# First attention with negated scores and a running minimum, and the inverse root moved behind the group's subtraction

## The edit

The query weights and bias are scaled by `-SCALE0` in place of `SCALE0`, and the four loaded blocks of bias are negated by VectorE ahead of the first row maximum, so the sum of score and bias is the negative. VectorE then takes a minimum. The exponentials use `scale=-1.0`, and the fourth head's takes the minimum itself as its bias, so that ScalarE waits for VectorE (`max_ok`) and not for GpSimd (`neg_ok`). GpSimd's negation of maxima is gone; it still subtracts. GpSimd masks all four bias blocks before its first subtraction, where blocks 2 and 3 came behind the first and second. In the loop, `inverse_std` comes after `subtract_max` of the same step, where it came before it.

```diff
         def exponent(act, m):
             x, r = EXP_FIRST, m % args
-            act.wait_ge(s["neg_ok"], m + 1)
+            act.wait_ge(s["max_ok"], 2 * QUAD * (m + 1))
             for t, arg in ((1, high[r]), (0, low[r])):
-                act.activation(arg[:, x, :], arg[:, x, :], ACT.Exp, bias=neg_top[r][:, t:t + 1]
+                act.activation(arg[:, x, :], arg[:, x, :], ACT.Exp, bias=top[r][:, t, x:x + 1], scale=-1.0
                                ).then_inc(s["exp_ok"], 1)
...
-                act.activation(prob[m % 2][x], p_t[n % 2][:, 0:S + P], ACT.Exp).then_inc(s["prob_ok"], 1)
+                act.activation(prob[m % 2][x], p_t[n % 2][:, 0:S + P], ACT.Exp, scale=-1.0).then_inc(s["prob_ok"], 1)
...
+        def negate_bias(dve, q):
+            dve.wait_ge(s["biased"], q + 1)
+            of = bias_q[:, QUAD * q:QUAD * (q + 1), :]
+            dve.tensor_scalar(of, of, -1.0, None, ALU.mult).then_inc(s["bias_ok"], 1)
+
         def row_max(dve, m, x):
...
             if x == 0 and m < quads:
-                dve.wait_ge(s["biased"], m + 1)
+                dve.wait_ge(s["bias_ok"], m + 1)
...
-                                         scale=1.0, scalar=-3.0e38, op0=ALU.add, op1=ALU.max,
+                                         scale=1.0, scalar=3.0e38, op0=ALU.add, op1=ALU.min,
...
-            dve.tensor_scalar(R.w_qkv[:, 0:P], R.w_qkv[:, 0:P], SCALE0, None, ALU.mult).then_inc(s["w_ok"], 1)
-            dve.tensor_scalar(R.b_qk[:, 0:1], R.b_qk[:, 0:1], SCALE0, None, ALU.mult).then_inc(s["w_ok"], 1)
+            dve.tensor_scalar(R.w_qkv[:, 0:P], R.w_qkv[:, 0:P], -SCALE0, None, ALU.mult).then_inc(s["w_ok"], 1)
+            dve.tensor_scalar(R.b_qk[:, 0:1], R.b_qk[:, 0:1], -SCALE0, None, ALU.mult).then_inc(s["w_ok"], 1)
...
             widen_bv(dve)
             third_part(dve, 1)
             add_bv(dve)
+            for q in range(quads):
+                negate_bias(dve, q)
             for m in range(2):
                 for x in range(QUAD):
                     row_max(dve, m, x)
...
         def subtract_max(pool, m):
...
-            pool.wait_ge(s["max_ok"], 2 * QUAD * (m + 1))
-            wait_if(pool, s["exp_ok"], 2 * (m - args + 1))
-            pool.tensor_tensor(neg_top[r][:], top[r][:, :, EXP_FIRST], R.minus_one[:].to_broadcast([P, 2]), ALU.mult
-                               ).then_inc(s["neg_ok"], 1)
...
-            mask_bias(pool, 0)
-            mask_bias(pool, 1)
+            for q in range(quads):
+                mask_bias(pool, q)
...
             subtract_max(pool, 0)
-            mask_bias(pool, 2)
             subtract_max(pool, 1)
-            mask_bias(pool, 3)
             for n in range(last):
                 b, g = divmod(n, quads)
+                if n + 2 < last:
+                    subtract_max(pool, n + 2)
                 if g == 0 and 0 <= b - 2 < B:
                     inverse_std(pool, b - 2)
-                if n + 2 < last:
-                    subtract_max(pool, n + 2)
```

More of the change, by code:

```diff
@@ L393, in first_half @@
         bv_wide = sb("bv_wide", [P, P])
-        neg_top = [sb(f"neg_top{r}", [P, 2]) for r in range(args)]
         best, first, pos_f = sb("best", [P, NT]), sb("first", [P, NT]), x_stats[:, :, 0]
@@ L448, in first_half @@
             "route", "mask_ok", "ranked", "counted", "routed", "owned", "fill_zero",
-            "e_turned", "e_ids_ok", "e_x_ok", "e_up_ok", "e_pre_ok", "e_hid_ok", "e_down_ok", "e_y_ok", "fill_ok", "neg_ok", "biased",
+            "e_turned", "e_ids_ok", "e_x_ok", "e_up_ok", "e_pre_ok", "e_hid_ok", "e_down_ok", "e_y_ok", "fill_ok", "biased", "bias_ok",
             "zeros_ok", "ones_ok", "qk_mm", "part1", "part2", "part3", "rest_ok", "v_mm", "v_ok", "scored", "max_ok",
@@ L735, in _ @@
         def _(pe):
-            pe.wait_ge(s["flags"], 7)
+            pe.wait_ge(s["flags"], 6)
             turn_x(pe, 0)
@@ L1302, in _ @@
             pool.memset(R.eps[:], LN_EPS).then_inc(s["flags"], 1)
-            pool.memset(R.minus_one[:], -1.0).then_inc(s["flags"], 1)
-            pool.wait_ge(s["flags"], 6)
+            pool.wait_ge(s["flags"], 5)
             pool.affine_select(out=R.ident[:], in_=R.ident[:], compare_op=ALU.not_equal, fill=1.0, base=0,
@@ L1926, in __init__ @@
         self.neg_half, self.eps, self.zeros = sb("neg_half", [P, 1]), sb("eps", [P, 1]), sb("zeros", [P, E * NT])
-        self.minus_one = sb("minus_one", [P, 1])
         self.mean_var, self.var_eps, self.rstd = sb("mean_var", [P, NT, 2]), sb("var_eps", [P, NT]), sb("rstd", [P, NT])
```

## The program it belongs to

```
xn = layernorm(x)
q, k, v = split(xn @ W_w.T + W_b)                # per head
attn = q k^T / sqrt(128), -inf above the diagonal
attn = attn + bias                               # bias[h, i, j] = rpb[j - i + 255, h]
w = softmax(attn)
out = (w v) @ proj_w.T + proj_b
y = xn + out
s = (y - mean(y)) / sqrt(var(y) + 1e-5) * ln_g + ln_b
```

## The kernel as it stood

| what | value |
|---|---|
| time, median of 3 runs | 716.57 us (715.13 to 719.05) |
| the profiled execution's own time | 718.05 us |
| its span | 715.2 us |
| TensorE matmul, busy | 608.2 us (85%) |
| GpSimd, busy | 470.0 us (66%) |
| VectorE, busy | 448.0 us (63%) |
| ScalarE, busy | 373.0 us (52%) |
| mean granted TensorE clock | 0.918 of full speed |
| chain that ended last | TensorE 63%, VectorE 11%, GpSimd 9%, issue 7%, ScalarE 5%, DMA 3% |

### Profiler output for the unedited kernel

One profiled execution on the slowest core, in us unless ns is written; L12 is line 12 of the kernel. 1 busy time (PEld: TensorE's weight loads), 2 busy tenths in 40 slices (PEclk: granted clock), 3 DMA queues, 4 the chain that ended last, 5 costly groups with the idle time before them and its releaser, 6 DMA issues.

```text
span 715.2 us, 15463 instructions
## 1 busy us (share of the span) xinstructions
PE 608.2 (85%) x4794; PEld 513.4 (72%) x4794; DVE 448.0 (63%) x1820; ACT 373.0 (52%) x905; POOL 470.0 (66%) x591
## 2 busy tenths in 40 slices
PE   4797899999999999899997189998994999999720
PEld 3485677777777777689997178787993999999610
DVE  6447988888888888554443555637771333333796
ACT  6544677787777777644443373323554333333331
POOL 8445578989889899545556562565774566666444
PEclk9578999999999999999999557999998999999965
DMA  8462554455454447147885300421112677772434
GB/s 256 148 187 88 185 152 150 141 178 161 134 152 147 150 142 239 51 143 231 235 236 171 107 16 0 163 99 38 59 51 87 182 234 234 242 238 94 141 118 118
DMA packets 68736, 105.42 MB, mean 147 GB/s; under 512 B 9584, under 2 KB 45936, under 8 KB 68656
## 3 DMA queue, kind: packets, MB, share of 16 engines
q1 hardware_dynamic: 58016, 77.84, 36.5%
q0 software_dynamic: 7616, 17.32, 6.8%
q10 hardware_dynamic: 3024, 9.29, 3.3%
HBM read 69.43 MB, written 34.98 MB: 146 GB/s over the span
## 4 chain that ended last, share of the span: by engine, by line
PE 63%; DVE 11%; POOL 9%; issue 7%; ACT 5%; DMA 3%; SPq 0%; ACTq 0%; DVEq 0%; POOLq 0%
PE a_p_s L1543 7%; POOL slots L1446 6%; PE a_p_o L646 4%; PE a_p_s L708 4%; PE a_p_s L618 4%; PE a_p_t L631 4%; PE a_p_t L633 3%; PE a_p_t L723 3%; PE a_p_t L632 3%; PE a_p_o L723 3%; PE a_p_misc L1555 3%; PE a_p_o L650 2%; PE a_p_t L1543 2%; PE a_p_qk L1555 2%; PE a_p_s L1507 2%
## 5 line engine op out<-in xcount | busy, mean ns | idle before, releaser
L1453 POOL DMA_INDIRECT tok<-a_e_ws,a_stacks x70 | 67.0, 957 | 43.5 <-DVE a_e_ws L1764 32.6
L863 ACT ACTIVATE a_prob_more<-a_p_t 128x384 f32<-128x384 f32 x128 | 63.1, 493 | 58.0 <-PE a_p_t L633 57.6
L955 DVE CUSTOM_DVE_ANT_0 a_high<-a_p_s,f_shared 128x256 f32<-128x256 f32 x168 | 69.9, 416 | 30.1 <-PE a_p_s L619 29.5
L1446 POOL DMA_INDIRECT slots<-k_xn,k_pos x64 | 64.6, 1009 | 28.4 <-issue 15.7
L1757 DVE TENSOR_TENSOR a_e_ws<-a_p_s,a_e_ws 128x512 f32<-128x512 f32 x39 | 27.0, 692 | 81.2 <-ACT a_e_ws L1670 81.2
L618 PE MATMUL a_p_s<-a_stacks 72*128 72x256 bf16 x256 | 73.3, 288 | 4.9 <-DMA a_stacks<-parts 2.5
L1230 POOL TENSOR_TENSOR a_high<-a_high,a_top 128x768 f32<-128x768 f32 x42 | 61.6, 1467 | 22.6 <-DVE a_top L955 22.0
L1276 POOL DMA_INDIRECT tok<-a_fill,a_e_ids x46 | 44.3, 963 | 42.5 <-DVE a_fill L1161 33.4
L1543 PE MATMUL a_p_s<-a_fill,a_stacks 128*128 128x256 f32 x236 | 58.7, 386 | 0.0
L619 PE MATMUL a_p_s<-a_stacks 72*128 72x128 bf16 x256 | 57.7, 225 | 0.0
L631 PE MATMUL a_p_t<-k_ident,a_low 128*128 128x128 f32 x168 | 48.7, 290 | 5.2 <-ACT a_prob_more L861 4.1
(11 more groups left out here) (294 smaller groups left out, 1892.0 us busy)
## 6 DMA issues: line engine op xcount, KB each, us to landing
a_stacks<-parts SPq DMA_DIRECT2D x64, 288.0 KB
a_stacks<-in_W SPq DMA_DIRECT2D x39, 384.0 KB, 3.3
a_e_ws<-in_W SPq DMA_DIRECT2D x23, 514.0 KB
slots<-a_fill ACTq DMA_DIRECT2D x21, 432.0 KB, 5.9
parts<-a_part SPq DMA_DIRECT2D x32, 192.0 KB, 2.5
a_stacks<-slots SPq DMA_DIRECT2D x35, 144.0 KB, 3.3
a_fill<-slots SPq DMA_DIRECT2D x27, 144.0 KB, 2.5
k_x<-in_x SPq DMA_DIRECT2D x8, 256.0 KB, 4.8
```

The lines of the kernel that those rows point to most:

```text
L863: act.activation(prob[m % 2][x], p_t[n % 2][:, 0:S + P], ACT.Exp).then_inc(s["prob_ok"], 1)
L955: dve.tensor_tensor_reduce(out=out[:, x, :], in0=p_s[n % banks][:, cols], in1=bias_q[:, h, at], scale=1.0, scalar=-3.0e38, op0=ALU.add, op ...
L1446: pool.indirect_dma_start(D["slots1"], bass.IndirectOffsetOnAxis(ap=R.pos[n][:, t:t + 1], axis=0), R.xn[:, t, :], None).then_inc(done, 16)
L1453: pool.indirect_dma_start(D["tok1"], bass.IndirectOffsetOnAxis(ap=x_in[r][:, k, P:P + 1].bitcast(I32), axis=0), y_out[r][:, k, :], None).t ...
```

## Forecast, written ahead of the run

The prediction took TensorE to set the time in the first attention, busy 47.20 of 50 us. It summed 716.6 us, 2 us of start-up and 4 us in the loop to 722 us, range 716 to 728.

## On the chip

Slower: a run takes 0.87% more time than it did.

| | before | after |
|---|---|---|
| time, median | 718.0 us (23 runs) | 724.12 us (23 runs) |
| ratio, 95% interval | | 1.0087 (1.0066 to 1.0109) |
| span of the profiled execution | 715.2 us | 720.9 us |
| GpSimd, busy | 470.0 us | 459.7 us |
| VectorE, busy | 448.0 us | 450.4 us |

What follows compares the result with a forecast made beforehand.

Steps and rivals of the forecast that it cites:

- Nothing comes back from the dropped negations of maxima: First attention: the 64 small negations GpSimd loses (0.19 us each) are off the path; next to nothing expected back.
- Start-up, 2 us for four VectorE negations of 128x1024: Before the first row maximum: up to 1.4 us each, 4.4 to 5.5 us in all; start-up grows 1.6 to 2.7 us.
- The root comes about 1.1 us late where GpSimd had been busy, 0.5 us where it had been idle: First attention: root behind a 1.46 + 0.82 us subtraction ends 1.1 us after VectorE wants it, nearer 0.5 us after GpSimd idleness.
- 0.3 us of TensorE time in the mean over 13 to 14 batches, 4 us: First attention: the late root costs TensorE 0.3 us per batch on average, 4 us in all, at most about 12.
- The row maxima held up behind the wait add to it, and the score banks bridge some: First attention: in-order VectorE's row maxima wait behind the late root too; score banks bridge some of the delay.
- TensorE has 0.18 us of slack at the transposes: First attention: transposes at 137.76 us need VectorE's second product with the root, ending at 137.58 us; only 0.18 us slack.

## Afterwards

### Why the prediction was right in its sum, and where its terms were off

The main cause of the slowdown is the order on GpSimd. Putting the inverse root of a batch's layer norm behind a subtraction of 1.47 + 0.83 us makes VectorE wait for it, 14 times and 9.1 us in all between 90 and 300 us. VectorE's second product with the root then ends later, and TensorE, which sets the time in this stage, cannot start its transposes of the attention's output until it has. In 13 of the batches these transposes came 5.1 us later in all behind the matmuls ahead of them, of the 5.4 us by which the stage grew. With the root alone put back ahead of the subtraction the kernel took 718.39 us, ratio 1.001 (0.9965 to 1.0054) to the one before; with the order alone changed in the kernel before, 724.35 us, ratio 1.0112 (1.0069 to 1.0155). The whole change has 1.0087.

- **Nothing comes back from the dropped negations of maxima.** Right. TensorE never waited for GpSimd in this stage, and with everything but the order changed the time was that of before (718.39 against 718.49 us).
- **Start-up, 2 us for four VectorE negations of 128x1024.** This term of the sum was mis-sized, and it is the step that failed: the estimate of up to 1.4 us each, doubled from a 128x512 operation of 0.69 us that reads PSUM and has two tensors. They took 2.49 us for all four, 0.62 us each, and fitted into VectorE's idle time: the first row maximum began at 29.01 us against 29.55 us before, so they held up nothing. The Trainium skill, "VectorE: DVE Perf Modes", section "The perf-mode tier table", gives fp32 in SBUF the 2x mode for `tensor_scalar` and 1x for `tensor_tensor`. The trace agrees, with 2.49 us for four times 1024 columns beside 0.69 us for one two-tensor operation over 512.
- **The root comes about 1.1 us late where GpSimd had been busy, 0.5 us where it had been idle.** Right: of the 14 waits of VectorE nine were of about 0.47 us and five of 0.83 to 1.08 us.
- **0.3 us of TensorE time in the mean over 13 to 14 batches, 4 us.** Right in kind and somewhat small. The stage from the first to the last output copy grew by 5.4 us; a wait of 0.47 us cost 0.31 us (15.78 against 15.47 us a batch) and one of 0.94 us cost 0.77 us. The forecast's 0.3 us is the cost of the short waits alone.
- **The row maxima held up behind the wait add to it, and the score banks bridge some.** The first half of this was not what costs. With VectorE's two products with the root each moved behind one more row maximum, VectorE never waited for the root, no maximum was held up by it, and the kernel was slower still, 727.54 us, as TensorE waited for the second product 13 times, 8.4 us in all. Of the second half, this much is seen: before, VectorE waited 0.16 us for scores between the two products, and they started 1.07 us apart; in the changed kernel that wait is gone and they start 0.82 us apart, so 0.25 us of the delay came back. Near the end of the stage, where the products had been 1.76 us apart and are now 0.82 us apart, a wait of 1.08 us cost only 0.2 us.
- **TensorE has 0.18 us of slack at the transposes.** Too much: it has about 0.04 us. Wherever TensorE waited for the second product, the transposes started 0.14 to 0.15 us after its end (138.87 and 139.01 us in one batch of the changed kernel), so of the 0.18 us before (137.58 to 137.76 us) 0.14 us were the hand-over.

The predicted 722 us (716.6, 2 and 4 add up to 722.6) stands 2 us under the measured 724.12 us. The start-up term was 2 us too high and the loop's 1.4 us too low, so two errors nearly cancelled, which is luck. A further 1.4 us lies in the base: the prediction was added to 716.57 us, and the kernel before took 718.0 us in the 23 runs beside the changed one. About 0.7 us remains open.

The Trainium skill, "PSUM — Partial Sum Buffer", section "Engine vs sequencer instructions", says that the queues of ScalarE, VectorE and GpSimd are strict first-in, first-out. The trace of the changed kernel agrees: the variance was there at 134.01 us, ahead of the start of the subtraction at 134.40 us, yet GpSimd came to the root's first operation only at 136.61 us, behind both parts of it.

### What to carry to other kernels

On an in-order engine, moving a short operation behind a long one is not free just because the engine has idle time: look at who uses the short one's result, and compare its new end with that user's start and with the slack of what follows the user. Take the hand-over out of that slack: a gap of 0.18 us held only 0.04 us. Here 0.9 us of GpSimd work (the root) fed a path with so little slack into TensorE, while nobody on that path waited for the 2.3 us subtraction moved ahead of it. Where such a move is wanted, splitting it helps: with the root between the two parts of the subtraction the kernel took 719.84 us, ratio 0.9998 (0.9956 to 1.004), and from the second output copy to the last it lost nothing (212.46 against 212.49 us, with the whole subtraction ahead of the root 217.91 us).

### What the runs showed of the hardware that was not expected

The start of TensorE's fast clock differed between executions whose work at start-up is the same. Stretches of the kernel with only the root put back (us, busy us of PE, PEld, DVE, ACT, POOL, then the granted clock, DMA share and GB/s):

```profile
30.00:45.00 15.00, 14.65 (x97) 11.49 (x95) 9.67 (x60) 6.37 (x16) 7.61 (x8) 0.62 0.47 138
45.00:60.00 15.00, 13.77 (x124) 11.11 (x123) 6.94 (x36) 7.24 (x20) 6.00 (x8) 0.89 0.54 169
```

And of the kernel with the root between the subtractions:

```profile
30.00:45.00 15.00, 14.64 (x72) 12.14 (x74) 8.60 (x53) 5.31 (x13) 6.86 (x7) 0.50 0.48 139
45.00:60.00 15.00, 15.00 (x99) 12.54 (x91) 3.86 (x24) 4.49 (x13) 3.64 (x4) 0.54 0.35 108
```

TensorE is busy 14.65 and 14.64 us of 15 in the first stretch, but in the second kernel the granted clock stays at 0.50, that is 1.2 GHz of 2.4, and mostly so in the next 15 us as well. The second kernel reaches its first output copy at 75.01 us, against 69.11 us: 5.9 us later, as much as the whole effect under study. Its median of 719.84 us, with 10 runs from 715.52 to 723.63 us, shows that this belongs to one execution and not to the kernel. Taken in stretches of 3 us, the granted clock is 0.50 in both kernels from 27 us on. It rises between 36 and 39 us in the first (0.69) and only between 57 and 60 us in the second (0.68), where TensorE had been busy 3.00 of 3 us in every stretch from 36 us on. From 30 to 36 us the busy times of TensorE in the two differ by 0.01 us a stretch. First the kernel with only the root put back, then the other:

```profile
36.00:39.00 3.00, 3.00 (x22) 2.88 (x21) 2.48 (x15) 2.47 (x6) 2.25 (x3) 0.69 0.63 182
```

```profile
36.00:39.00 3.00, 3.00 (x18) 2.88 (x16) 2.49 (x15) 2.47 (x6) 2.25 (x3) 0.50 0.60 152
57.00:60.00 3.00, 3.00 (x27) 2.38 (x19) 1.29 (x8) 1.39 (x4) 1.30 (x1) 0.68 0.02 5
```

What decided it was not tried. When a stage is to be compared by single profiles, measure it between two events inside it.
